# Graph convolution with a residual norm: logarithm clamped inside the max, second layer in 32-column parts

## What was changed

- Both ssp layers of the edge loop drop the clamp instruction of VectorE: the existing max becomes max(min(ln(...), 60 ln 2), linear value). The -ln 2 moves into the biases (a second row of ones in the attributes meets a row of -ln 2 in the weights; `m2_bias` gets it once), and Ln loses its scale of 0.5.
- Each second-layer matmul with 128 stationary columns becomes four with 32 columns, each writing 32 output partitions.
- The output stage of ScalarE, TensorE and VectorE stands in both branches instead of once behind them.
- The residual add x + bias moves from VectorE in the start phase to GpSimd behind its gathers, as 25 adds; `x` is loaded in one transfer, later.
- The instructions of the last group are reordered on VectorE.

The tile copy of the edge loop is on ScalarE in both versions.

```diff
-            x_v = x.rearrange("(t p) f -> p t f", p=P)
-            for i in range(3):
-                a, b = X_CUTS[i], X_CUTS[i + 1]
-                sp.dma_start(z[:, a:b, :], x_v[:, a:b, :]).then_inc(x_loaded[i], 16)
...
+            sp.dma_start(z[:, :, :], x.rearrange("(t p) f -> p t f", p=P)).then_inc(x_loaded, 16)
...
+            pool.wait_ge(x_loaded, 16)
+            pool.wait_ge(bias_loaded, 64)
+            for t in range(NTILES):
+                last = pool.tensor_tensor(z[:, t, :], z[:, t, :], o2_bias[:, :], ALU.add)
+            last.then_inc(xb_ready, 1)
...
             def ln1(g, k):
                 b = k % 2
-                act.wait_ge(clamp1_done, g + 1)
-                nc.scalar.activation(e1[:, b, :], e1[:, b, :], ACT.Ln, bias=half_one[:, 0:1], scale=0.5)\
-                  .then_inc(ln1_done, 1)
+                act.wait_ge(exp1_done, g + 1)
+                nc.scalar.activation(e1[:, b, :], e1[:, b, :], ACT.Ln, bias=half_one[:, 0:1]).then_inc(ln1_done, 1)
...
             def ln2(g, k, half=None):
                 b = k % 2
-                act.wait_ge(clamp2_done, count(g, half))
-                nc.scalar.activation(part(e2[:, b, :], half), part(e2[:, b, :], half), ACT.Ln, bias=half_one[:, 0:1],
-                                     scale=0.5).then_inc(ln2_done, 1)
+                act.wait_ge(exp2_done, count(g, half))
+                nc.scalar.activation(part(e2[:, b, :], half), part(e2[:, b, :], half), ACT.Ln, bias=half_one[:, 0:1])\
+                  .then_inc(ln2_done, 1)
...
-            with act.If(widest_span > WIN - 1):
-                edges(False)
-            with act.Else():
-                edges(True)
...
+            with act.If(widest_span < WIN):
+                edges(True)
+                outputs()
+            with act.Else():
+                edges(False)
+                outputs()
...
-                            last = nc.tensor.matmul(u2[b][:, h, j * F:(j + 1) * F], a1[:, b, e0:e0 + P],
-                                                    m2_sb[:, kf, :], start=False, stop=(kf == KF - 1),
-                                                    skip_group_check=True)
+                            for c in range(0, P, TWIN):
+                                last = nc.tensor.matmul(u2[b][c:c + TWIN, h, j * F:(j + 1) * F],
+                                                        a1[:, b, e0 + c:e0 + c + TWIN], m2_sb[:, kf, :], start=False,
+                                                        stop=(kf == KF - 1), skip_group_check=True)
...
-            nc.vector.memset(m1_sb[:, :], 0.0).then_inc(zeros_ready, 1)
+            nc.vector.memset(m1_sb[:, :], -LN2).then_inc(m1_filled, 1)
...
+                nc.vector.tensor_scalar(m2_bias[:, :], m2_bias[:, :], -LN2, None, ALU.add).then_inc(m2_bias_ready, 1)
-            def clamp1(g, k):
-                b = k % 2
-                dve.wait_ge(exp1_done, g + 1)
-                nc.vector.tensor_scalar(e1[:, b, :], e1[:, b, :], EXP_MAX, None, ALU.min).then_inc(clamp1_done, 1)
...
-                nc.vector.scalar_tensor_tensor(out=a1[:, b, :].rearrange("p (h e) -> p h e", h=KF), in0=u1[b],
-                                               scalar=-LN2, in1=e1[:, b, :].rearrange("p (h e) -> p h e", h=KF),
-                                               op0=ALU.add, op1=ALU.max).then_inc(a1_ready, 1)
-
-
-            def residual(i):
-
-                a, b = X_CUTS[i], X_CUTS[i + 1]
-                dve.wait_ge(x_loaded[i], 16)
-                nc.vector.tensor_tensor(z[:, a:b, :], z[:, a:b, :],
-                                        o2_bias[:, :].unsqueeze(1).to_broadcast([P, b - a, F]), ALU.add)\
-                  .then_inc(xb_ready, 1)
-
-            between = {6: square_cosine, H1_BEFORE_M1: lambda: residual(0),
-                       H1_BEFORE_M1 + 1: lambda: (clamp1(0, 0), residual(1)), H1_BEFORE_M1 + 2: lambda: act1(0, 0)}
+                nc.vector.scalar_tensor_tensor(out=a1[:, b, :].rearrange("p (h e) -> p h e", h=KF),
+                                               in0=e1[:, b, :].rearrange("p (h e) -> p h e", h=KF), scalar=LN_MAX,
+                                               in1=u1[b], op0=ALU.min, op1=ALU.max).then_inc(a1_ready, 1)
+
+
+            between = {6: square_cosine, H1_BEFORE_M1 + 3: lambda: act1(0, 0)}
...
-            residual(2)
-
-            def clamp2(g, k, half=None):
-                dve.wait_ge(exp2_done, count(g, half))
-                e = part(e2[:, k % 2, :], half)
-                nc.vector.tensor_scalar(e, e, EXP_MAX, None, ALU.min).then_inc(clamp2_done, 1)
...
-                nc.vector.scalar_tensor_tensor(out=e, in0=u2_part(b, half), scalar=-LN2, in1=e,
-                                               op0=ALU.add, op1=ALU.max).then_inc(wf_ready, 1)
+                nc.vector.scalar_tensor_tensor(out=e, in0=e, scalar=LN_MAX, in1=u2_part(b, half),
+                                               op0=ALU.min, op1=ALU.max).then_inc(wf_ready, 1)
...
-                if mid:
-                    clamp2(s - 1, k - 1)
                 if mid and fits:
                     match_own(s - 1, (k - 1) % UNROLL)
-                if not edge or s + 1 < NG:
-                    clamp1(s + 1, k + 1)
...
-    attr[attrs] = 1
+    attr[attrs:attrs + 2] = 1
```

More of the change, by code:

```diff
@@ L45 @@
 EXP_MAX = 2.0 ** 60
+LN_MAX = 60 * math.log(2.0)
 CUTOFF = 10.0
@@ L163, in gnn_resnorm_kernel @@
         xT_loaded = [sem(f"xT_loaded{i}") for i in range(4)]
-        X_CUTS = [0, 8, 12, NTILES]
-        x_loaded = [sem(f"x_loaded{i}") for i in range(3)]
+        x_loaded = sem("x_loaded")
         att_loaded = [sem(f"att_loaded{i}") for i in range(2)]
         consts_ready = sem("consts_ready")
-        zeros_ready = sem("zeros_ready")
+        m1_filled = sem("m1_filled")
+        m2_bias_ready = sem("m2_bias_ready")
         setup_step = sem("setup_step")
@@ L184, in gnn_resnorm_kernel @@
         exp1_done = sem("exp1_done")
-        clamp1_done = sem("clamp1_done")
         ln1_done = sem("ln1_done")
@@ L190, in gnn_resnorm_kernel @@
         exp2_done = sem("exp2_done")
-        clamp2_done = sem("clamp2_done")
         ln2_done = sem("ln2_done")
@@ L263, in _ @@
                 if i == 1:
-                    sp.wait_ge(zeros_ready, 1)
+                    sp.wait_ge(m1_filled, 1)
                     for r in (0, AR):
@@ L429, in _ @@
             act.wait_ge(banks_open, 1)
-            act.wait_ge(bias_loaded, 64)
+            act.wait_ge(m2_bias_ready, 1)
             lay_bias(0, 0)
@@ L491, in o_norm, with outputs @@
                         last.then_inc(y_ready, 1)
[L493 to L502, removed]
+            def outputs():
+                act.wait_ge(bias_loaded, 64)
+                for c in range(CHUNKS + 2):
+                    if c < CHUNKS:
+                        o_exp(c)
+                    if c >= 2:
+                        o_rstd(c - 2)
+                    if c < CHUNKS:
+                        o_ln(c)
+                    if c >= 2:
+                        o_norm(c - 2)
+            with act.If(widest_span < WIN):
[4 more added lines that the diff above has]
+                outputs()
         @block.tensor
@@ L664, in edges @@
                     step(s, s % UNROLL, fits, s // UNROLL)
[L666 to L669, removed]
             def o1(c):
@@ L692, in o2, with outputs @@
                 last.then_inc(o2_done, 1)
[L694 to L700, removed]
+            def outputs():
+                pe.wait_ge(o_loaded, 32)
+                pe.wait_ge(agg_added, NG)
+                o1(0)
+                for c in range(CHUNKS):
+                    if c + 1 < CHUNKS:
+                        o1(c + 1)
+                    o2(c)
+            with pe.If(widest_span < WIN):
+                edges(True)
+                outputs()
+            with pe.Else():
+                edges(False)
+                outputs()
         @block.vector
@@ L883, in step @@
                     start = dve.value_load(base_i[0:1, bass.ds(s - 4, 1)], min_val=0, max_val=N)
-                if mid:
-                    clamp2(s - 1, k - 1)
                 if mid and fits:
                     match_own(s - 1, (k - 1) % UNROLL)
-                if not edge or s + 1 < NG:
-                    clamp1(s + 1, k + 1)
-                if mid and fits:
                     place_own(s - 1, (k - 1) % UNROLL)
@@ L909, in window_start @@
                     return dve.value_load(base_i[0:1, n:n + 1], min_val=0, max_val=N) if fits else None
+                starts = [window_start(n) for n in range(g - 3, g + 1)]
                 if fits:
                     match_own(g, k)
[L913 to L916, removed]
                     place_own(g, k)
                     weigh_own(g, k)
[L919 to L926, removed]
+                    add_own(g - 3, win_sum[(g - 3) % 2], starts[0])
+                for half in range(2):
+                    filt(g, k, half)
+                    message(g, k, g // UNROLL, half)
```

(21 more changed lines are left out.)

## The computation

```python
h1 = x @ aw_W + aw_b
C = 0.5 * (cos(edge_weight * (PI / CUTOFF)) + 1.0)
Wf = ssp(ssp(edge_attr @ m1_W + m1_b) @ m2_W + m2_b) * C[:, None]
msg = h1[src] * Wf
agg = segment_sum(msg, dst, num_segments=n_nodes)
out = ssp(agg @ o1_W + o1_b) @ o2_W + o2_b
result = layernorm(x + out)
```

## The kernel as it stood

| engine | busy, share of span | largest groups of instructions: count, mean ns of one |
|---|---|---|
| PE (TensorE matmul) | 653.2 us, 95% | second layer L547 x1664, 388; first layer L533 x832, 402 |
| DVE (VectorE) | 628.9 us, 92% | max L772 x104, 1215; max L810 x105, 1208; product L818 x105, 1207; clamp L764 x104, 703; clamp L801 x105, 685 |
| ACT (ScalarE) | 594.4 us, 87% | Ln L380 x104, 1137; Ln L401 x105, 1135; bias L394 x104, 1028; Exp L375 x104, 1024; Exp L388 x105, 1009; tile copy L409 x104, 370 |
| POOL (GpSimd) | 461.3 us, 67% | gather L344 x416, 1081 |

### Its profile

The page is one execution under the profiler, slowest core; times in us unless marked ns, Lnnn a source line. Parts: engine busy times, 40 slices in busy tenths (PEclk is TensorE's granted clock), DMA queues, the critical chain, the costliest instruction groups (busy, mean ns, idle before and its releaser), DMA issues.

```text
span 686.3 us, 15991 instructions
## 1 busy us (share of the span) xinstructions
PE 653.2 (95%) x5276; PEld 491.2 (72%) x5276; DVE 628.9 (92%) x1098; ACT 594.4 (87%) x691; POOL 461.3 (67%) x451
## 2 busy tenths in 40 slices
PE   6959999999999999999999999999999999997992
PEld 5837777777777777777777777777777777773671
DVE  4549999999999999999999999999999999993785
ACT  2129999999999999999999999999999999982574
POOL 3047887777777777777777777777777777770000
PEclk9969999999999999999999999999999999998997
DMA  8943334434343443434343343434344443330022
GB/s 267 363 157 109 107 111 142 129 108 128 108 129 111 123 125 109 128 108 129 109 128 111 125 123 111 126 110 127 112 125 114 123 122 114 108 102 16 24 69 95
DMA packets 40792, 83.83 MB, mean 122 GB/s; under 512 B 8260, under 2 KB 19679, under 8 KB 40775
## 3 DMA queue, kind: packets, MB, share of 16 engines
q0 software_dynamic: 19968, 54.55, 26.5%
q1 hardware_dynamic: 20807, 29.07, 13.9%
HBM read 77.11 MB, written 6.48 MB: 122 GB/s over the span
## 4 chain that ended last, share of the span: by engine, by line
POOL 48%; issue 24%; DMA 11%; PE 10%; DVE 3%; ACT 1%; SPq 1%; POOLq 1%; DVEq 0%; ACTq 0%
POOL msg L344 48%; DMA msg<-h_table,idx_now 10%; PE psum L678 3%; PE psum L547 2%; PE psum L690 2%; PE psum L517 2%; DMA xT_sb<-in_xT 1%; PE psum L533 1%; POOL idx_now L327 1%; DVE a L974 1%; DVE z L781 0%; DVE stats L989 0%; ACT z L488 0%; DVE h_sb L791 0%; ACT e L466 0%
## 5 line engine op out<-in xcount | busy, mean ns | idle before, releaser
L344 POOL DMA_INDIRECT msg<-h_table,idx_now x416 | 449.6, 1081 | 156.2 <-issue 115.9
L547 PE MATMUL psum<-m_sb,a 128*128 128x256 f32 x1664 | 390.6, 388 | 5.8 <-issue 5.8
L547 PEld LDWEIGHTS psum<-m_sb,a 128*128 128x128 f32 x1664 | 310.1, 191 | 55.3 <-issue 7.6
L818 DVE TENSOR_TENSOR msg<-e,msg 128x1024 f32<-128x1024 f32 (+1 forms) x105 | 126.7, 1207 | 2.6 <-DMA msg<-h_table,idx_now 2.4
L772 DVE SCALAR_TENSOR_TENSOR a<-psum,e 128x1024 f32<-128x1024 f32 x104 | 126.4, 1215 | 1.2 <-ACT e L380 1.2
L810 DVE SCALAR_TENSOR_TENSOR e<-psum,e 128x1024 f32<-128x1024 f32 (+1 forms) x105 | 126.8, 1208 | 0.6 <-ACT e L401 0.5
L380 ACT ACTIVATE e<-e,half_one 128x1024 f32<-128x1024 f32 x104 | 118.3, 1137 | 6.6 <-DVE e L764 6.6
L394 ACT ACTIVATE psum<-m_bias 128x1024 f32<-128x1024 f32 x104 | 106.8, 1028 | 16.0 <-PE psum L652 4.1
L401 ACT ACTIVATE e<-e,half_one 128x1024 f32<-128x1024 f32 (+1 forms) x105 | 119.1, 1135 | 1.2 <-DVE e L801 1.2
L375 ACT ACTIVATE e<-psum 128x1024 f32<-128x1024 f32 x104 | 106.5, 1024 | 13.4 <-PE psum L533 11.6
L533 PE MATMUL psum<-att,m_sb 64*128 64x256 f32 x832 | 117.7, 402 | 0.0
(11 more groups left out here) (73 smaller groups left out, 303.6 us busy)
## 6 DMA issues: line engine op xcount, KB each, us to landing
att<-in_attrT SPq DMA_DIRECT2D x52, 256.0 KB, 2.8
msg<-h_table,idx_now POOLq DMA_INDIRECT x416, 2.8
h_table<-h_sb SPq DMA_DIRECT2D x12, 256.0 KB, 5.7
out<-z SPq DMA_DIRECT2D x5, 512.0 KB
z<-in_x SPq DMA_DIRECT2D x1, 1664.0 KB, 13.2
xT_sb<-in_xT SPq DMA_DIRECT2D x1, 1152.0 KB, 10.6
xT_sb<-in_xT SPq DMA_DIRECT2D x2, 512.0 KB, 6.3
xT_sb<-in_xT SPq DMA_DIRECT2D x1, 1024.0 KB, 8.1
```

The source lines that it names most:

```text
L344: pool.indirect_dma_start(msg[:, k % UNROLL, j * F:(j + 1) * F], None, h1_table, bass.IndirectOffsetOnAxis(idx_now[:, k // UNROLL, i:i + 1 ...
L547: last = nc.tensor.matmul(u2[b][:, h, j * F:(j + 1) * F], a1[:, b, e0:e0 + P], m2_sb[:, kf, :], start=False, stop=(kf == KF - 1), skip_gro ...
L818: nc.vector.tensor_tensor(rows, part(e2[:, k % 2, :], half), rows, ALU.mult).then_inc(msg_ready, 1)
```

## On the chip

Faster: a run takes 3.5% less time than it did.

The changed kernel took 666.54 us, median of five runs (658.26 to 669.25), against 688.07 us before: a ratio of 0.9653, 95% interval 0.9592 to 0.9714. On another chip it took 660.25 us against 686.92 us, a ratio of 0.9622 (0.959 to 0.9654).

What follows compares the result with a forecast made beforehand. The prediction took PE, VectorE and ScalarE together to bound the edge loop, with ScalarE the limit after the change. Loop 11 us, start 2 us, tail and output stage 2 us sum to 15 us: 673 us, range 658 to 690.

Steps and rivals of the forecast that it cites:

- three engines hold the step together: Edge loop: no single engine limits; of 180 us PE is busy for all, VectorE 178.68, ScalarE 175.44.
- the gathers would ease: Edge loop, GpSimd: a gather beside a clamp took 1.24 us against a mean of 1.08, so it should ease.
- four 32-column parts run side by side: Second layer on PE: sixteen rounds take 3.6 us instead of 3.65; with the restart, 0.1 to 0.2 us saved a step.
- spare the restart behind the placing: Edge loop on PE, between placing and second layer: the restart may go, within the 0.1 to 0.2 us saved.
- ScalarE becomes the limit, at 5.37 us: Edge loop: ScalarE keeps all its work, 175.44/180 of 5.51 us, and becomes the limit.
- the step falls to 5.4 us and the loop gains 11 us: Edge loop: the step falls from 5.51 to about 5.4 us, 104 x 0.11 = 11 us.
- the start phase gains 2 us: Start phase: the residual add, 2.2 us of it in one piece, leaves the chain; 2 us counted.
- tail and output stage give 2 us: After the edge loop: the tail and the output stage in the branch save 2 us.
- the residual adds on GpSimd end before they are wanted: End of kernel: the residual adds on GpSimd end before the output stage wants them; no size given.
- The strongest way to slower: Second layer: each round pays about 28 ns, 16 rounds add 0.45 us a step, kernel takes 731 us; slower 0.13.

## Afterwards

### Why the prediction was right, and which of its terms were mis-sized

The main cause: TensorE sets the length of a step of the edge loop, before and after, and the second layer in 32-column parts shortened its step from 5.51 to 5.31 us; the loop got 19.9 us shorter in the profiled executions. The removed clamps do not shorten the loop by themselves, but the parts gain nothing without their removal. With the clamps gone and the second layer whole, the step stayed at 5.51 us and the kernel took 0.9895 of the time before. With the parts and the clamps left on VectorE, the step was 5.62 us and the kernel took 1.0138 of it. Both together took 0.9622 to 0.9653.

- *That three engines hold the step together, so that less work on VectorE pays only as far as the others let it.* Right in what it forecast: VectorE's relief alone gave nothing. TensorE alone held the 5.51 us, since the step stayed there with the clamps gone, and the others came in only when TensorE had less to do. Among them was a fourth, GpSimd. With the parts and the clamps kept, VectorE waited for gathered rows at 50 products, 27.1 us in all, and 52 gather issues of 416 took over 1.5 us, against 9 before and 2 and 5 in two executions of the changed kernel; an issue of 0.95 us became one of 1.96 us where both clamps fell into it. The prediction saw that the gathers would ease, and did not see that this was a condition. GpSimd's mean issue does not tell its need: it was 1,081 ns before, 1,018 ns in the changed kernel, and 1,062 ns with the clamps gone and the second layer whole, where one issue a step still took 1.34 to 1.47 us beside VectorE's product. With gaps of 0.30 us, four such issues and a copy of indices fill the step in all three. The Trainium skill, on its page "SBUF — State Buffer", section "SBUF: two separate sides", says that GpSimd cannot write the descriptors of its transfers while VectorE runs an operation in a mode that takes both ports, and names the lock that they share. The stretched issues beside the clamps agree; that a lock is the means was not measured here.

- *That four 32-column parts run side by side, save 0.1 to 0.2 us a step, and also spare the restart behind the placing.* Right, at the upper end: 0.20 us came, 0.09 us in the second layer (3.65 to 3.56) and 0.12 us between placing and second layer (0.34 to 0.22). With the second layer whole again both numbers came back. That what fell away there is a restart was not measured by itself. The Trainium skill, on its page "TensorEngine Tiling (Array Packing)", section "Key Properties", says that a change of tiling mode drains TensorE. Placing and second layer now have the same 32-column form, and the time between them fell, which agrees.

- *That ScalarE becomes the limit, at 5.37 us, so that the step falls to 5.4 us and the loop gains 11 us.* This step failed. The loop gained 19.9 us, because TensorE's 5.31 us set the step and ScalarE needs only 5.20 us: that was the step when a quarter of the second layer was taken off TensorE, with the others waiting for ScalarE. With the tile copy taken off ScalarE instead, the step stayed at 5.31 us. The 5.37 us came from its busy share, 175.44 of 180 us. But that share did not count work alone: with ScalarE paced by TensorE, as in the changed kernel, it reads 180.00 of 180 us, although 0.11 us of each step was to be had.

- *That the start phase gains 2 us, since a residual add leaves its chain.* The term was too small and named the lesser cause: the loop's first first-layer matmuls came 8.0 us earlier in the profiled executions. Putting only the branch order back cost 4.7 us at that point: TensorE stood for 4.10 us instead of 1.21, and its granted clock was 0.50 (the 1.2 GHz level) from 40 to 44 us, where the changed kernel beside it had 1.00. Of this, 2.4 us were left in the medians (662.62 against 660.25 us), which is not clear of the noise. The residual adds can account for little: the matmuls that open the banks ahead of the loop started at 36.56 us before, at 35.70 and 36.36 us in two executions of the changed kernel, and at 36.01 us in the kernel before with the parts alone, which still had those adds there. That kernel, with the old branch order too, reached its first first-layer matmuls at 46.62 us, 4.3 us ahead of the kernel before: it had no second pause, and its clock was back at 1.00 from 46 us on. So these 4.3 us came without any edit of the start; whether the parts or chance gave them, one execution cannot tell. In the kernel before there was a second pause of 1.41 us, and a granted clock of 0.50 from 38 to 50 us; the clock fell (0.79 on the mean from 36 to 38 us) after TensorE had stood still for 2.02 us, and the pause of 4.41 us followed. The windows view shows the clock (us, then busy us of the engines, clock, DMA share, GB/s):

```profile
38.00:42.00 4.00, 0.00 (x0) 0.00 (x0) 2.65 (x2) 3.24 (x4) 1.08 (x1) 0.50 0.36 112
42.00:46.00 4.00, 2.31 (x5) 1.78 (x6) 1.23 (x1) 0.72 (x1) 3.09 (x4) 0.50 0.32 86
46.00:50.00 4.00, 4.00 (x11) 3.06 (x11) 0.00 (x0) 0.00 (x0) 3.09 (x4) 0.50 0.39 118
```

  The changed kernel was granted 0.50 from 38 to 40 us and 1.00 from 42 us on. What made the second pause was not tried.

- *That tail and output stage give 2 us, and the residual adds on GpSimd end before they are wanted.* The size came in one profiled execution of the changed kernel and not in another. From the last second layer to the first output matmul it was 10.4 us before, 8.8 us in the first and 10.9 us in the second, on the other chip; the output stage gave 0.4 us in both. Before, VectorE waited 2.4 us for the last gather. The first changed execution had no such wait, and the second waited 0.85 us for its last gather and 0.50 us for an earlier one. The adds on GpSimd did end in time: in the first at 608.7 us, and VectorE's first use of them began at 609.9 us.

- *The strongest way to slower, 28 ns for each round of parts, as the placing seemed to pay.* It did not come: 16 rounds took 3.56 us, 223 ns each, against 228 ns for a pass of the whole layer.

In all, 15 us were forecast, and 21.5 us by the medians on one chip and 26.7 us on another came; the profiled executions, of which the changed kernel's is its shortest, differ by 30.0 us. The forecast was short by the loop's term, 11 us for 19.9, and the start's, 2 us for 8.0. That the time still fell into the range is owed to the range's width and not to these terms. The changed kernel's runs on the first chip spread from 658 to 669 us. The mean granted clock was 0.989 in the two shortest and 0.982 to 0.985 in the others; no trace of a long one shows where the time went, and this stays open.

### What to carry to other kernels

When several engines are busy for nearly all of a steady stretch, relieve all that stand near the limit at once: here two edits were worth nothing or less than nothing to the loop alone, and 0.20 us a step together. Don't take the next limit from an engine's busy share; take a piece of work off one engine at a time and read which step length comes out. Matmuls that follow one another in the same column split can save the time between them even where the operands fill the whole array: 0.12 us a step here. With the taken branch first in the code the loop started 4.7 us earlier in the profile, but less than that arrives if the end then waits for something else.

### What the runs showed of the hardware that was not expected

- Entering the taken branch behind a long untaken one held TensorE for 4.10 us, against 1.21 us where it stood first; the 2.9 us more have no wait that the profile shows. The Trainium skill, on its page "Runtime: NRT & Kernel Launch", section "Instruction fetch mechanics", says that a taken branch to code outside the prefetched pages stops an engine until that code is fetched. The pause agrees; the fetch itself was not looked at.
- A 128-column float32 second layer was not slower in four 32-column parts: 3.56 against 3.65 us for eight whole matmuls, with four times the instructions.
- GpSimd's gather issue of 0.95 us grew to 1.96 us beside two VectorE operations of 0.69 us each on 128x1024 float32, and to 1.45 us beside one product of two such operands, of 1.22 us, in a kernel without clamps.
